# Grouped attention: shifts and exponentials in four groups, the low part of g behind the shifts

### What does this kernel compute?

```python
qn = layernorm(x, ln_q_g, ln_q_b)
q = qn @ Wq * scale
kv = media @ Wkv
k, v = jnp.split(kv, 2, axis=-1)
q, k, v = (split_heads(q), split_heads(k), split_heads(v))
sim = jnp.einsum('bhid,bhjd->bhij', q, k)
sim = jnp.where(media_mask[:, None, None, :], sim, neg_inf)
attn = jax.nn.softmax(sim, axis=-1)
out = jnp.einsum('bhij,bhjd->bhid', attn, v)
attn_out = out.transpose(0, 2, 1, 3).reshape(x.shape[0], x.shape[1], INNER) @ Wo
x = x + jnp.tanh(attn_gate) * attn_out
```

### What does the change do?

The 13 tiles are shifted and exponentiated in four groups of 4, 4, 3 and 2 tiles instead of three of 6, 4 and 3. VectorE makes the low part of g behind all shifts instead of behind the first. The first run of the values' products takes four tiles instead of three, the second nine instead of ten. GpSimd's waits follow the new groups.

```diff
-    GROUPS = [range(0, 6), range(6, 10), range(10, KT)]
-    PV_RUNS = [range(0, 3), range(3, KT)]
+    GROUPS = [range(0, 4), range(4, 8), range(8, 11), range(11, KT)]
+    GROUP_OF = [n for n, tiles in enumerate(GROUPS) for k in tiles]
+    PV_RUNS = [range(0, 4), range(4, KT)]
...
                     pool.sem_inc(pool_passed, 1)
-                    pool.wait_ge(exped, NG * J + (1 if k < 6 else 2 if k < 10 else 3))
+                    pool.wait_ge(exped, NG * J + GROUP_OF[k + 1] + 1)
                     pool.tensor_tensor(both, both, p[:, k:k + 2, :], ALU.add).then_inc(added_up, 1)
...
                 highest(J)
-                shift(J, j, 0)
+                for n in range(NG):
+                    shift(J, j, n)
                 if not ending:
                     g_low(J + 1)
-                shift(J, j, 1)
-                shift(J, j, 2)
                 if started:
                     invert(J - 1)
                     normalise(J - 1)
```

### Where does the old version spend its time?

One profiled execution on the slowest core, in us unless ns is written; L12 is line 12 of the kernel. 1 busy time (PEld: TensorE's weight loads), 2 busy tenths in 40 slices (PEclk: granted clock), 3 DMA queues, 4 the chain that ended last, 5 costly groups with the idle time before them and its releaser, 6 DMA issues. The chain is left out here.

```text
span 5118.2 us, 81444 instructions
## 1 busy us (share of the span) xinstructions
PE 4692.9 (92%) x29848; PEld 3515.4 (69%) x29848; DVE 3804.8 (74%) x5177; ACT 3103.2 (61%) x4597; POOL 2649.3 (52%) x1802
## 2 busy tenths in 40 slices
PE   7999999999988999799999969886999999999997
PEld 6777777777757777456666659665777777777766
DVE  6899899889975333566767746336989899899984
ACT  5777777777762545355666530224777777777762
POOL 4787787787761332111111123002877787787771
PEclk9999999999998999799999989997999999999998
DMA  1000000000000000222223200111000000000000
GB/s 54 6 7 4 4 7 6 3 7 4 1 17 27 1 0 0 52 39 43 44 42 50 36 35 0 55 59 35 7 6 4 6 7 4 4 8 4 1 1 33
DMA packets 41959, 93.02 MB, mean 18 GB/s; under 512 B 13712, under 2 KB 31376, under 8 KB 40464
## 3 DMA queue, kind: packets, MB, share of 16 engines
q1 hardware_dynamic: 41616, 88.48, 7.9%
HBM read 55.80 MB, written 2.10 MB: 11 GB/s over the span
## 5 line engine op out<-in xcount | busy, mean ns | idle before, releaser
L766 POOL TENSOR_TENSOR L_attn_sums<-L_attn_sums,L_attn_probs 128x1024 f32<-128x1024 f32 x512 | 1230.0, 2402 | 92.5 <-POOL L_attn_sums L766 69.7
L1034 ACT ACTIVATE L_attn_probs<-L_attn_ps_s,L_attn_bias 128x512 f32<-128x512 f32 x1664 | 1104.6, 689 | 97.2 <-PE L_attn_ps_s L803 80.7
L944 DVE TENSOR_TENSOR L_attn_ps_x<-L_attn_probs,L_attn_ps_x 128x512 f32<-128x512 f32 x1408 | 979.1, 695 | 134.2 <-ACT L_attn_probs L1034 91.3
L956 DVE TENSOR_TENSOR L_attn_probs<-L_attn_probs,L_attn_ps_x 128x3072 f32<-128x3072 f32 (+2 forms) x384 | 933.7, 2459 | 96.3 <-PE L_attn_ps_x L852 96.3
L1040 ACT ACTIVATE L_attn_probs<-L_attn_probs 128x3072 f32<-128x3072 f32 (+2 forms) x384 | 775.7, 2052 | 111.9 <-DVE L_attn_probs L956 108.9
L839 PE MATMUL L_attn_ps_u<-L_attn_probs,L_attn_v_sb 128*64 128x256 f32 (+1 forms) x6656 | 777.4, 384 | 0.0
L801 PE MATMUL L_attn_ps_s<-L_attn_g_hi,L_attn_ctx_hi 128*128 128x512 f32 x1664 | 703.5, 423 | 33.6 <-ACT L_attn_probs L1034 25.8
L1558 ACT ACTIVATE L_cross_probsT<-L_cross_ps_st 128x512 f32<-128x512 f32 (+1 forms) x832 | 492.1, 597 | 343.8 <-PE L_cross_ps_st L1302 326.2
L802 PE MATMUL L_attn_ps_s<-L_attn_g_lo,L_attn_ctx_hi 128*128 128x512 f32 x1664 | 661.1, 397 | 0.0
L1440 DVE TENSOR_REDUCE L_cross_part<-L_cross_ps_s 128x1 f32<-128x804 f32 x512 | 497.2, 992 | 217.5 <-PE L_cross_ps_s L1289 215.4
L803 PE MATMUL L_attn_ps_s<-L_attn_g_hi,L_attn_ctx_lo 128*128 128x512 f32 x1664 | 658.3, 396 | 0.0
(11 more groups left out here) (283 smaller groups left out, 8755.7 us busy)
## 6 DMA issues: line engine op xcount, KB each, us to landing
L_cross_kx<-A SPq DMA_DIRECT2D x256, 100.5 KB, 2.8
L_attn_ctx_in<-in_ctxT SPq DMA_DIRECT2D x64, 201.0 KB, 2.4
memory_ctx<-in_ctx SPq DMA_DIRECT2D x8, 832.0 KB, 5.9
Bw<-in_ctxT SPq DMA_DIRECT2D x8, 804.0 KB, 4.5
memory_ctxT<-in_ctxT SPq DMA_DIRECT2D x8, 804.0 KB, 4.3
A<-in_L_mlp_w SPq DMA_DIRECT2D x4, 1024.0 KB, 6.2
X<-in_x SPq DMA_DIRECT2D x4, 512.0 KB, 5.6
L_norm_wq<-in_L_w_wq SPq DMA_DIRECT2D x2, 1024.0 KB, 9.2
```

Source lines behind the costliest of these rows:

```text
L766: pool.tensor_tensor(both, both, p[:, k:k + 2, :], ALU.add).then_inc(added_up, 1)
L944: dve.tensor_tensor(high[:, :] if k == KT - 1 else ps_x[:, :], tile, ps_x[:, :], ALU.max).then_inc(maxed, 1)
L956: dve.tensor_tensor(s, s, ps_x[:, :].unsqueeze(1).to_broadcast([P, count, W]), ALU.subtract).then_inc(shifted, 1)
L1034: act.activation(probs[j % 2][:, k, :], ps_s[(KT * j + k) % 4][:, :], ACT.Identity, bias=bias[:, KT * b + k:KT * b + k + 1]).then_inc(take ...
```

### How fast was the old version?

| what | before |
|---|---|
| median of 3 runs | 5118.02 us (5115.58 to 5158.77) |
| the profiled execution, time / span | 5119.94 us / 5118.2 us |
| PE (TensorE) busy | 4692.9 us, 92% |
| DVE (VectorE) busy | 3804.8 us, 74% |
| ACT (ScalarE) busy | 3103.2 us, 61% |
| POOL (GpSimd) busy | 2649.3 us, 52% |
| steady stretch 500 to 700 us in grouped attention | PE 195.14, DVE 179.84, ACT 151.19, POOL 160.28 us; granted clock 1.00 |

### Faster or slower?

The edit cost 1.7% of the run time.

The changed kernel took 5224.63 us (median of 4 runs, 5217.72 to 5227.13). Against the kernel before, run beside it (5115.58, 5118.02, 5158.77 and 5159.40 us, median 5138.4), the ratio is 1.0167, with a 95% interval of 1.0107 to 1.0227: slower, clear of the noise, though the interval leaves open whether by 2%. The kernel before has now and then an execution near 5157 us among those at 5110 to 5123 us (2 of the 4 here, and 3 of 17 in the runs of the experiments, these with a mean granted clock of 0.958 in place of 0.967), which is why that interval is wide; what slows those is open. Against the median of the 17 runs, 5117.67 us, the ratio would be 1.021, and it is this one that compares with the ratios of the experiments. The span of the two profiled executions, 5225.4 and 5118.2 us, differs by 107.2 us.

The account below looks back on a forecast made before the run. TensorE was taken to set the pace, waiting on VectorE. 0.75 + 0.15 = 0.9 us, averaged to 0.8 us over 128 steps, gave 102 us more: 5220 us, slower by 2%, range 5165 to 5260.

Parts of the forecast that it names:

- The main cause: Ahead of the sums and next scores, TensorE waits for g's low part, made after 7.5 us of shifts, then 0.68 us.
- The delay of the sums: In the grouped attentions, the sums start 8.2 us after the first shift instead of 7.47: 0.75 us later.
- The later turning of the maxima: The short run's fourth tile costs TensorE 0.46 us, moved into a 0.32 us gap: turning some 0.15 us later.
- An even 0.8 us for all 128 steps: Both grouped attentions: 0.9 us summed, less where ScalarE or VectorE had slack, so 0.8 us average, 102 us in all.
- The other side: the exponentials begin earlier: If ScalarE's exponentials set the step, up to 1.07 us gained, 0.4 perhaps remaining: 5067 us; faster by over 1%: 0.05.

### Why was the prediction right, and where its steps missed?

**The main cause.** The low part of g, moved behind all shifts, is ready 7.9 us after the first shift began, and TensorE, which may not start the sums and the next scores without it, stands still. The changed kernel took 5224.63 us, a ratio of 1.0167 to the runs of the kernel before beside it, and 1.021 to the 5117.67 us that the kernel before took (median) beside the kernels that follow. With the low part moved alone, and groups and runs as before, it took 5205.99 us (ratio 1.0177); with all of the change but the low part behind the first shift, 5098.84 us (0.9952); behind the third of four shifts, 5076.43 us (0.9929). So the slowdown comes with this move and goes with it: 88 us by the move alone, and 19 us more with the finer groups and the longer short run on top (between two sets of runs).

**The time.** 5220 us was forecast, in a range of 5165 to 5260 us, and 5224.63 us was measured. Direction and cause were as forecast. That the time came out within 5 us is in part luck: two errors of the sum cancel. It had the ordinary steps too dear by 0.2 us (112 times, 22 us) and the ends of batches too cheap by 2.2 us (14 times, 31 us).

**The delay of the sums, forecast at 0.75 us in each step (8.2 us after the first shift in place of 7.47).** (Its own figures, 7.5 + 0.68 - 7.47, give 0.71 us.) It was 0.47 us in the step that the forecast had read: the sums start at 7.94 us. Two steps later it was 0.89 us (7.05 us before), but this step too grew by only 0.64 us (22.07 to 22.71 us): before, ScalarE was still busy with the exponentials and took the first scores 2.33 us after the sums had begun, and in the changed kernel 1.58 us after, so that its slack took up a part. The forecast added the durations of the shifts, 7.5 us; in a row they take 7.28 us, as each starts some 0.08 us before the record of the one ahead ends. One more group in a row costs 0.06 us (7.28 against 7.22 us for three), where the forecast had 0.13 us. The Trainium skill, on its page "VectorE: DVE Perf Modes", section "The TRN2 errata", says that operations which read SBUF pay a fixed cost for each instruction, and gives (N + 151) / 0.96 ns for a float32 `tensor_tensor` add of N elements; by that the estimate for 2048 and 1024 elements is 2291 and 1224 ns. The trace agrees within 1% for one instruction, 2284 and 1214 ns (a subtraction, with one operand in PSUM); for one more instruction in a row it has 0.06 us, less than the fixed 151 / 0.96 = 157 ns of that estimate.

**The later turning of the maxima, forecast at 0.15 us.** With the run of four tiles alone the kernel took 5122.85 us, a ratio of 1.0006 with an interval of 0.9986 to 1.0025: no cost that can be measured, and no gain either, though TensorE's gap was filled. TensorE waited for ScalarE instead, 26.0 us against 12.9 us in one layer, and at 4 of 14 ends of batches its clock fell. In the changed kernel the term is there, near its forecast size: from the sums to the next first shift it took 15.10 us in the first step of a batch, against 15.00 us in the kernel with the low part moved alone and 14.99 us before. So it was in four of the seven ordinary steps of a batch, 0.10 us; in the other three the two kernels with the late low part took the same 14.77 us. The two kernels differ in the groups as well as in the run, so that the 0.10 us of the run is worked out and not isolated.

**An even 0.8 us for all 128 steps.** This is the step that failed. It was read from one ordinary step. There the loss is 0.60 us (six steps took 138.69 us against 135.08). But the step that ends a batch lost 3.00 us (26.38 against 23.38), 14 times. In it TensorE has no values to make between the spreading of the maxima and the sums, so it gets there sooner (before, 5.03 us after the first shift) and now waits 3.17 us for the low part. Behind that wait its granted clock is 0.51, the lower level of 1.2 GHz. What the lower clock costs was seen in the kernel with the low part behind the third shift, where ends of batches with the same wait of 2.05 us took 25.25 us with it and 23.72 us without it: 1.53 us. With the low part moved alone (a wait of 2.68 us) it was the same, 26.22 and 24.70 us, against 23.38 us before: there the wait costs 1.3 us and the clock 1.5 us. In the changed kernel the clock fell at all 14 ends; they took 26.24 to 26.62 us, and two, with a longer stretch at the lower level, 27.34 and 27.72 us. If each holds 1.53 us, 21 us of the loss are the clock; that part is worked out and was not isolated in the changed kernel, as none of its ends kept the higher level. In sum 112 x 0.60 + 14 x 3.00 = 109 us, near the 102 us forecast and the 107.2 us between the spans.

**The other side: the exponentials begin earlier.** It was named with 5067 us, should ScalarE set the step. It does to a degree, but only where the low part is on time: with the low part behind the third shift the scores are taken 8.87 us after the first shift instead of 9.38, and the kernel took 5076.43 us. In the changed kernel ScalarE has nothing to take: it waited 87.4 us for scores between 300 and 1500 us, against 30.2 us before. The parts don't add for the same reason: the low part late costs 88 us to the kernel before (5205.99 - 5117.67), but 126 us on top of the rest of the change, which by itself gains 19 us. By itself the rest lets TensorE begin the sums 7.02 us after the first shift instead of 7.47; where the low part holds the sums until 7.94 us that is worth nothing, and what is left of the rest is its cost, the fourth shift and the later turning.

### What carries over to other kernels?

A small instruction that another engine waits for has a latest place in the order, and it is found from the moment at which that engine arrives: moved up to there it is free or better than free (behind the third shift, 5076.43 us, against 5098.84 us behind the first), one 1.2 us instruction later it costs 2.9% (5224.63 against 5076.43 us). Look for the step in which the waiting engine arrives earliest, here the last of each batch, and not only at the typical one. A gap filled on one engine is a gain only if the engine that it meets next is ready too.

### What did the runs show of the hardware?

TensorE's clock can fall after a short wait, and at a delay. One place of the kernel, the end of a batch, comes 14 times in an execution, and the six kernels that ran have idle times of different length there. By the granted clock in the profiled execution of each, in windows of half a microsecond:

| idle time of TensorE at the end of a batch | kernel | ends at which the granted clock fell to 0.50 |
|---|---|---|
| 1.33 us | before | 0 of 14 |
| 1.65 us | changed, low part behind the first shift | 0 of 14 |
| 1.77 us | before, short run of four tiles | 4 of 14 |
| 2.05 us | changed, low part behind the third shift | 5 of 14 |
| 2.68 us | before, low part behind all shifts | 10 of 14 |
| 3.17 us | changed | 14 of 14 |

In the first three the idle time stands among the scores, in the others ahead of the sums, so that the length is not all in which they differ. Behind an idle time of 3.17 us the granted clock was 0.51, that is 1.2 GHz, over the next 3.1 us of full work in the step shown above. Behind 2.68 us, and behind 2.05 us, the first three or four matmuls of the scores still ran at the higher level in the rows read here, and then it fell; the timeline of the kernel with the low part behind the third shift:

```profile
585.54 0.40 PE L803 MATMUL L_attn_ps_s<-L_attn_g_lo,L_attn_ctx_hi 128*128 128x512 f32 x1
585.78 0.39 PE L804 MATMUL L_attn_ps_s<-L_attn_g_hi,L_attn_ctx_lo 128*128 128x512 f32 x1
...
586.28 0.63 PE L803 MATMUL L_attn_ps_s<-L_attn_g_lo,L_attn_ctx_hi 128*128 128x512 f32 x1
586.71 0.63 PE L804 MATMUL L_attn_ps_s<-L_attn_g_hi,L_attn_ctx_lo 128*128 128x512 f32 x1
```

Within one execution of that kernel the same 2.05 us led to the fall at one end of a batch and not at the next (granted clock 0.63 against 1.00). The Trainium skill, on its page "TensorE: Matmul & The Clock Gate", section "What's actually happening", says that "the default state is throttled, and activity releases the throttle", and that when the level changes varies with where the chip's own monitoring stands; the two unlike ends behind equal waits agree with that.
